# Second batch's recurrent layer one slot closer, routing one slot sooner, row scaling in four pieces

### What does this kernel compute?

```python
x = x + _L0_attn_a_ref(_layernorm(x), W)
x = x + _L0_ffn_ref(_layernorm(x), gate_w, expert_bias, w1, w2, w3)
x = x + _L0_attn_b_ref(_layernorm(x), Wi, Wf, Wg, conv_i, conv_f, g_norm_weight, Wo)
x = x + _L0_ffn_ref(_layernorm(x), gate_w, expert_bias, w1, w2, w3)
...
def ffn(x):                                  # 8 experts, hidden 352, top 2 of a softmax
    scores = softmax(x @ gate_w.T)
    _, sel = top_k(scores + expert_bias, 2)
    # each token's row times its score, through both of its experts, summed
    h = silu(xe @ w1[e]) * (xe @ w3[e])
    out[token] += h @ w2[e]
...
def recurrent(x):                            # along the 512 tokens of each sequence
    i, f, g = x @ Wi, x @ Wf, x @ Wg
    i, f = conv4(i, conv_i), conv4(f, conv_f)        # causal, per channel
    f = sigmoid(f); i = silu(i) * (1 - f)
    h[t] = f[t] * h[t-1] + i[t]
    return (h * rsqrt(mean(h*h) + eps) * g_norm_weight * silu(g)) @ Wo
```

### What does the change do?

In halves 2 and 3 the second batch's recurrent stages move one slot forward, the norm and the routing behind them too; in half 3 the numbering, ids and experts move from slot 21 to 22, in half 2 they stay in slot 23. The scaling of rows comes in four pieces with slots of their own, not in two, in halves 1 to 3. POOL fetches the first rows of half 3 from two jobs sooner on, those of half 4 from one job sooner on.

```diff
--- before.py
+++ after.py
@@ -1013,21 +1013,21 @@
         FIRST_FETCH = 58
         ROOTS_IN_HEADS = {26: 0, 42: 1, 59: 2}
         IN_FIRST = {'stats': 4, 'apply': 5, 'turn': 6, 'logits': 7, 'softmax': 8, 'exp': 8, 'top': 9, 'first': 10, 'second': 11,
-                    'ranks': 12, 'weigh': 12, 'scale': (12, 13), 'slots': 13, 'spread': 14, 'lanes': (15, 16), 'number': 17,
+                    'ranks': 12, 'weigh': 12, 'scale': (12, 13, 13, 14), 'slots': 13, 'spread': 14, 'lanes': (15, 16), 'number': 17,
                     'ids': 17, 'experts': 18, 'taps': 19}
 
 
-        def later(first, scale):
-            at = {'add x': (0, 1), 'stats x': (1, 2), 'apply x': (2, 3), 'turn x': (3, 4), 'project': (4, 6), 'taps': (4, 6),
-                  'conv f': (4, 7), 'tanh': (5, 8), 'conv i': (5, 8), 'gate': (5, 8), 'silu': (6, 9), 'recur': (6, 9),
-                  'squares': (7, 10), 'finish': (8, 10), 'means': (8, 10), 'out': (10, 11),
-                  'stats y': (10, 12), 'apply y': (11, 13), 'turn y': (12, 14),
-                  'logits': 15, 'softmax': 15, 'exp': 15, 'top': 16, 'first': 16, 'second': 17, 'ranks': 18, 'weigh': 17,
-                  'scale': scale, 'slots': 18, 'spread': 19, 'lanes': (19, 20), 'number': 20, 'ids': 20, 'experts': 20,
-                  'root x': (-2, -1), 'rms': (6, 8), 'root y': (8, 10)}
+        def later(first, scale, number):
+            at = {'add x': (0, 1), 'stats x': (1, 2), 'apply x': (2, 3), 'turn x': (3, 4), 'project': (4, 5), 'taps': (4, 5),
+                  'conv f': (4, 6), 'tanh': (5, 7), 'conv i': (5, 7), 'gate': (5, 7), 'silu': (6, 8), 'recur': (6, 8),
+                  'squares': (7, 9), 'finish': (8, 9), 'means': (8, 9), 'out': (9, 10),
+                  'stats y': (9, 11), 'apply y': (10, 12), 'turn y': (11, 13),
+                  'logits': 14, 'softmax': 14, 'exp': 14, 'top': 15, 'first': 15, 'second': 16, 'ranks': 17, 'weigh': 16,
+                  'scale': scale, 'slots': 17, 'spread': 18, 'lanes': (18, 19), 'number': number, 'ids': number, 'experts': number,
+                  'root x': (-2, -1), 'rms': (6, 7), 'root y': (7, 8)}
             return {k: tuple(n + first for n in slots) if type(slots) is tuple else slots + first for k, slots in at.items()}
 
-        IN_LATER = {1: later(3, (17, 18)), 2: later(1, (18, 19))}
+        IN_LATER = {1: later(3, (17, 18, 19, 19), 20), 2: later(1, (17, 18, 19, 20), 21)}
         LAST_SLOT = {0: JOBS, 1: 24, 2: JOBS, 3: JOBS}
         ADDS_IN_LAST = (4, 5)
 
@@ -1107,12 +1107,12 @@
                 a.wait_ge(s_eq, m + 1)
                 a.activation(injobid[:, :, 0, :], injob[:], ACT.Copy, scale=idhi[:, 0:1]).then_inc(s_in, 1)
 
-        def scale_scalar(m, part2):
+        def scale_scalar(m, quarter):
 
             a = nc.scalar
             hf = m % 2
             a.wait_ge(s_wts, m + 1)
-            for i in range(TB * part2, TB * part2 + TB):
+            for i in range(2 * quarter, 2 * quarter + 2):
                 for k in range(TOPK):
                     ins = a.activation(xs[:, i, k, :], xh[:, HT * hf + i, :], ACT.Copy, scale=wts[:, k, i:i + 1])
             ins.then_inc(s_scaled, 1)
@@ -1228,7 +1228,8 @@
                     norm_scalar(b, IN_HEADS[f"apply{b}"].index(U))
             for k in range(2):
                 if exp and U == IN_HEADS[f"scale{k}"]:
-                    scale_scalar(0, k)
+                    scale_scalar(0, 2 * k)
+                    scale_scalar(0, 2 * k + 1)
             for b in range(3):
                 if not exp and U + 1 == IN_HEADS[f"turn{b}"]:
                     turn_scalar(1, b, BK_X)
@@ -1255,7 +1256,7 @@
             sp = nc.sync
             flat = xs_d[m].rearrange("(p i k) c -> p i k c", p=P, i=HT)
             for k in range(2):
-                sp.wait_ge(s_scaled, 2 * m + k + 1)
+                sp.wait_ge(s_scaled, 4 * m + 2 * k + 2)
                 sp.dma_start(flat[:, TB * k:TB * k + TB], xs[:, TB * k:TB * k + TB]).then_inc(s_xs, 16)
 
         def gather_pool(J):
@@ -1487,7 +1488,7 @@
                 prepare_scalar(m + 1, "exp")
             if s == at["spread"]:
                 prepare_scalar(m + 1, "high")
-            for k in range(2):
+            for k in range(4):
                 if s == at["scale"][k]:
                     scale_scalar(m + 1, k)
 
@@ -1716,7 +1717,7 @@
 
 
             m, s = divmod(J, JOBS)
-            return (J - ROWS, max(17 + s // 2, J - 9), max(2 * JOBS - 1, J - 9), max(3 * JOBS - 3 + s // 2, J - 9))[m]
+            return (J - ROWS, max(17 + s // 2, J - 9), max(2 * JOBS - 3 + s // 2, J - 9), max(3 * JOBS - 4 + s // 2, J - 9))[m]
 
         def jobs_pool():
```

### What did one profiled run look like?

How to read it: one execution, slowest core, us unless ns; L and a number is a source line. 1 busy time by engine, 2 the same in 40 slices (tenths; PEclk the granted TensorE clock), 3 DMA queues, 4 the chain that set the end, 5 groups by cost and what they waited for, 6 DMA issues and landing times.

```text
span 604.4 us, 11571 instructions
## 1 busy us (share of the span) xinstructions
PE 470.7 (78%) x3860; PEld 335.8 (56%) x3889; DVE 327.6 (54%) x746; ACT 334.7 (55%) x656; POOL 303.5 (50%) x324
## 2 busy tenths in 40 slices
PE   2772999988988679779786998983988986769791
PEld 1441566655656456557564676772556765547570
DVE  4655776895894887333361177745467644121121
ACT  1433778988887766635563365465356455334350
POOL 3101455573563335836636475744566732576541
PEclk9865579998998877799999799998699987798996
DMA  5046035253264920201321311212211212321213
GB/s 143 6 118 114 9 103 94 48 132 76 37 144 141 233 83 5 53 23 40 69 72 43 97 41 43 31 33 99 98 36 40 37 26 84 108 84 40 40 35 117
DMA packets 36563, 43.52 MB, mean 72 GB/s; under 512 B 5996, under 2 KB 31492, under 8 KB 36484
## 3 DMA queue, kind: packets, MB, share of 16 engines
q1 hardware_dynamic: 30620, 30.72, 20.0%
q0 software_dynamic: 5888, 12.07, 8.0%
HBM read 25.91 MB, written 15.86 MB: 69 GB/s over the span
## 4 chain that ended last, share of the span: by engine, by line
PE 50%; ACT 16%; DVE 12%; issue 9%; another core or an unknown queue 6%; POOL 3%; DMA 3%; SPq 0%; ACTq 0%; DVEq 0%; POOLq 0%
PE ps L1360 8%; PE ps L1363 8%; PE ps L1376 7%; ACT PP L876 4%; PE ps L773 4%; PE ps L1326 3%; ACT E L885 3%; PE ps L757 2%; ACT xT L1117 2%; PE ps L735 2%; PE ps L759 2%; PE ps L518 2%; PE ps L1330 2%; PE ps L797 2%
## 5 line engine op out<-in xcount | busy, mean ns | idle before, releaser
L1282 POOL DMA_INDIRECT token_out<-ysb,id_out x92 | 92.8, 1008 | 114.5 <-ACT ysb L1441 91.3
L1501 DVE TENSOR_TENSOR hid<-silu,ps 128x352 f32<-128x352 f32 x92 | 47.8, 520 | 156.0 <-PE ps L1363 67.6
L925 POOL TENSOR_TENSOR PP<-PP,E 128x512 f32<-128x512 f32 x64 | 81.9, 1280 | 94.8 <-ACT PP L876 94.7
L829 DVE TENSOR_SCALAR A<-ps 128x1024 int32<-128x1024 int32 x80 | 97.4, 1222 | 27.4 <-PE ps L735 26.3
L1272 POOL DMA_INDIRECT tiled<-scaled_rows,id_in x92 | 89.9, 977 | 26.1 <-issue 25.2
L876 ACT ACTIVATE PP<-A,feps 128x1024 f32<-128x1024 f32 x80 | 92.2, 1153 | 12.2 <-DVE A L829 12.2
L1342 ACT ACTIVATE turned<-ps 128x512 f32<-128x512 f32 (+2 forms) x104 | 56.9, 547 | 75.2 <-PE ps L1330 45.4
L1376 PE MATMUL ps<-room,turned 128*128 x552 | 81.5, 285 | 16.5 <-ACT ysb L1441 15.4
L1360 PE MATMUL ps<-room,turned 128*128 x184 | 79.0, 513 | 16.5 <-ACT silu L1434 11.9
L1376 PEld LDWEIGHTS ps<-room,turned 128*128 128x128 f32 x552 | 71.8, 198 | 20.4 <-issue 20.4
L1363 PE MATMUL ps<-room,turned 128*128 x184 | 75.6, 495 | 0.0
(11 more groups left out here) (204 smaller groups left out, 667.5 us busy)
## 6 DMA issues: line engine op xcount, KB each, us to landing
QS<-parts SPq DMA_DIRECT2D x24, 192.0 KB
KS<-parts SPq DMA_DIRECT2D x24, 192.0 KB
parts<-room SPq DMA_DIRECT2D x32, 128.0 KB, 2.4
scaled_rows<-xT SPq DMA_DIRECT2D x8, 512.0 KB
yb<-token_out SPq DMA_DIRECT2D x8, 512.0 KB
room<-in_L_ffn_w_dram SPq DMA_DIRECT2D x2, 1408.0 KB, 8.0
tiled<-scaled_rows,id_in POOLq DMA_INDIRECT x92
token_out<-ysb,id_out POOLq DMA_INDIRECT x92
```

Of the source, the lines that this page charges most:

```text
L829: v.tensor_scalar(A[:, U % 3, :].bitcast(I32), ps[:, bank:bank + 2, :].rearrange("p k t -> p (k t)").bitcast(I32), 0x7fffffff, None, ALU.b ...
L925: g.tensor_tensor(w, w, E[:, hh % 4, :], MUL).then_inc(s_PD, 1)
L1282: g.indirect_dma_start(yr_d[m], bass.IndirectOffsetOnAxis(ap=id_out[:, m % 2, s:s + 1], axis=0), ysb[:, J % OUTS, :], None).then_inc(s_ret ...
```

### What were the times without the change?

| | us or share |
|---|---|
| median of 3 executions | 604.09 (600.78 to 606.53) |
| the profiled execution, its time | 607.23 |
| the profiled execution, its span | 604.4 |
| busy PE / PEld / DVE / ACT / POOL | 78% / 56% / 54% / 55% / 50% |
| mean granted TensorE clock | 0.884 |
| chain that ended last: PE / ACT / DVE / issue / unknown queue / POOL / DMA | 50% / 16% / 12% / 9% / 6% / 3% / 3% |

### What did the forecast say?

PE works for 78% of the span, but other engines hold jobs back in the stretches touched. Terms -3.5 (border 2 to 3), -2.5 (border 3 to 4), -2.0 (hiding), +3.0 (packed slots) gave -5.0 us: 599 us, 591 to 606.

### What happened to the run time?

The edit cost 1.7% of the run time.

The changed kernel took 617.53 us (609.36 to 622.27), the kernel before 605.10 us beside it; the ratio of runs taken side by side is 1.0170, 95% interval 1.0121 to 1.0219. It is slower. Ratios leave disturbed (slow) executions out, so a ratio can differ from the quotient of two medians.

The account below looks back on a forecast made before the run.

Parts of the forecast that it names:

- the packed recurrent stages: Slots 4 to 9: scan (1.22 us) and first convolution (2.31 us) share one DVE slot of about 2.3 us; about +1.5 us a half.
- the sum: The prediction's total of its terms: -3.5 - 2.5 - 2.0 + 3.0 = -5.0 us, or 599 us.
- The hiding: Second batch's projection stands inside ACT's 3.44 us wait for an output buffer, hiding perhaps 1 us of it in each half.
- the likeliest case: The forecast itself: 5.0 us faster, 599 us.
- the two returns: Border between halves 2 and 3: POOL's first row fetch stands behind two returns of 1.0 us each; about 0.5 us gained.
- The border between halves 2 and 3: Routing a slot earlier removes the weights wait, the lane wait and part of two returns there: 3.5 us gained.
- ACT's wait for the weights: Border between halves 2 and 3: ACT waits 2.27 us for routing weights before scaling rows; 2.3 us to go.
- PE's wait for the lane tile: Border between halves 2 and 3: PE's second numbering block waits for the last lane tile; about 0.7 us to go.
- The border between halves 3 and 4: PE waits 2.85 us in its order for the lane tile; about 2.5 us to go, the earlier fetch bringing little.
- Scaling in pieces: Scaling work, 2.4 us per half of it, stays; in four pieces it still delays ACT by as much.
- The case against: Packed slots starve PE, 5 us in each half, its clock falls, borders stay bound by row transfers: 611 us; slower by over 1%: 0.11.

### Why was the prediction wrong?

The forecast was 599 us, 5 us faster; 617.5 against 605.1 us was measured, 1.70% slower by the runs taken side by side.

**The main cause: the packed recurrent stages (the second batch's stages one slot closer to the first's), which the sum had at +1.5 us a half, with 1 us a half hidden against it.** Alone in the kernel before, the packing made 614.0 us of 603.1 (ratio 1.0215); the changed kernel without it fell from 1.0170 to 1.0064. The step that failed is the size of this term. It saw 5 us of DVE work in a slot of 2.3, charged 1.5 of the 2.7 us that overflow, and took 1 us back for a projection that would stand inside a wait of ACT (3.44 us before, still 2.65 us after). But the next job's gated product (silu times the second up-projection), which PE must turn, stood behind scan, product and convolution on DVE, which took them in program order: in the changed kernel PE waited 3.48 us for it in half 2 and 3.00 us in half 3. The six slots around it took 26.8 us instead of 24.2 in half 2, and 27.7 instead of 24.5 in half 3; with the stages unpacked and the rest of the change kept, they took 25.7 and 20.9. Against the kernel before that is 5.9 us where the sum had a net 1 us; the three slots behind gave back 0.8 and 0.5. The hiding turned around: the second batch's projection also has to wait until the first batch's convolution has emptied its bank, 2.31 us of PE's time in half 3. And the clock was left out of the likeliest case: behind its 3.48 us wait, PE's six down matmuls took 1.49 us and not 0.83, and the granted clock of the stretch was 0.94, where it had been 1.00, the upper level of 2.4 GHz throughout; part of it ran at the lower one, 1.2 GHz.

Not all of the packing's price stands in these slots. With the packing alone they lost 2.1 and 1.8 us of some 11 us; 3.6 and 4.8 us more stood in the routing slots behind them, for which the sum had no term, with PE doing the same work at a granted clock of 0.85 and 0.75 (before 1.00 and 0.87). In the changed kernel, which routes a slot sooner, those slots took 19.9 and 26.4 us, before 19.3 and 29.5. What the trace of the packing alone shows of it is, in half 2, a wait of PE of 2.38 us for a silu instead of 0.44, with two matmuls behind it in 1.54 us instead of 0.85; the cause of that loss stays open.

**The second cause: POOL's fetch plan, which the sum counted only as a part of the two returns, a gain of about 0.5 us.** Alone the new plan cost 0.81% of the time; on top of the packed stages 1.31 points (the two intervals overlap), without them but with the sooner routing 0.95 points. In the changed kernel itself its price is less firm: with the old plan put back the ratio was 1.0163 (a wide interval, 1.0073 to 1.0252) against 1.0170, no difference, while the medians were 610.3 and 617.5 us and slots 2 to 6 of half 3 were back at 13.1 us. So the price is between about nothing and 8 us, by three of the four comparisons 5 to 8 us. The step that failed looked only at when the first row is fetched. The plan before sent nine fetches behind the last return, and with them POOL came to the root of the norm ahead of the recurrent layer, a small operation of its own that needs DVE's variance, at 431 us, where it waited 4.66 us with nine jobs' rows on the way. With two fetches per return only six were out when POOL stood 6.26 us in that wait, and PE waited 5.74 us for the seventh. The trace shows POOL doing nothing else in that wait, although the ids of all rows were there. The Trainium skill says so of the queue: the page "PSUM — Partial Sum Buffer", section "Engine vs sequencer instructions", calls the queues of ScalarE, VectorE and GpSimdE strictly first in, first out; the trace agrees, with the fetch at 441.02 us behind the root's wait. The border itself did get 3.0 us shorter; slots 2 to 6 of half 3 then took 26.4 instead of 13.0 us. With unpacked stages 5.4 us of such a loss came back in slots 6 to 12 (20.9 us with the new plan, 26.3 with the old); with packed stages nothing did (27.7 and 26.9).

**The border between halves 2 and 3** was to give 3.5 us: 2.3 for ACT's wait for the weights, 0.7 for PE's wait for the lane tile, 0.5 for the returns. Both waits did go, though the second was 0.34 us in the trace of the kernel before and not 0.7. But the slots ahead of that border took 19.9 us (19.3 before), and what the border won came from the fetch: with unpacked stages and the old plan, border and slots were 20.4 and 19.1 us, before 19.9 and 19.3. Ending the waits won nothing that these traces show; in that kernel PE was busy 17.1 us and not 15.7 with the 102 matmuls of those slots, at a granted clock of 0.91 instead of 1.00.

**The border between halves 3 and 4** was to give 2.5 us. Numbering in the last slot finds all lanes ready, and PE no longer stops for them: in every trace with the sooner routing the sixteen numbering matmuls run unbroken. The border took 13.2 us instead of 16.4, and 13.2 to 15.0 us in all traces with the sooner routing. Its routing slots took 26.4 instead of 29.5 us; with the old fetch plan in the changed kernel it was 29.2, so that second gain is not firm. This is the part that held, though the sooner fetch for half 4 was not tested apart from it.

**Scaling in pieces** was said to change nothing, and no run shows otherwise. In half 1, where it takes a third slot, two traces of the changed kernel with the old fetch plan differ by 2 us (85.9 us with pieces, 83.8 with two blocks, from the second job of half 1 to the fifth of half 2). But two kernels whose half 1 is the same, the kernel before and the one with the packing alone, differ there by more, 83.8 and 86.6 us.

**The case against**, packed slots that starve PE, a clock that falls and borders that stay as they are, 611 us, named the right mechanism and had a chance of 0.11. Its 5 us a half is more than the packed slots lost (2.6 and 3.3 us), the borders did get shorter, and it did not have the fetch.

### What carries over to other kernels?

When two chains are moved closer on an in-order engine, list what that engine does in each slot and look for the one that now holds both long pieces: what counts is not the sum over the slots but which instruction of the critical loop stands behind them, and for how long its reader waits. A prefetch plan is to be read up to the next blocking instruction of its queue: what matters is how many fetches are out when the queue stops there, and what was put back to get them out sooner. A change made of several parts is best priced part by part: here two that cost 0.8% and 2.2% alone stood beside two that together cost nothing measurable. The parts need not add up, though: the first two together cost 3.46%, and with the other two beside them only 1.70%.

### What did the runs show of the hardware?

An indirect transfer mostly occupies POOL for 0.94 to 1.0 us, with 0.30 us until the next one when they stand back to back, so a fetch and a return take about 2.55 us of POOL per job (0.95 + 0.30 + 1.00 + 0.30), more than the 2.29 us of an undisturbed slot; late fetches are made up for slowly.

The granted clock is not fixed by the program alone. In slots 17 to 22 of half 2 it was 0.84 in the changed kernel with the old fetch plan and 1.00 in the one with three fetches a job, which are the same program up to the end of that stretch; the stretch took 21.98 and 19.88 us. A single trace's gain or loss of 2 us in such a stretch is therefore no evidence.
